# Splitting a tile's block-quantization chain in two and moving the next tile's front behind the second group

## The diff under test

`p2_chain` does the reduce and the constants for two groups at a time, and `p2_group` does what the loop body over the groups did. The first chain is emitted behind GELU 1, the second behind the next tile's front; GELU 3 and groups 0 and 1 are emitted ahead of that front, groups 2 and 3 behind the second chain.

```diff
+        def p2_chain(pair):
+            o = 64 * pair
+            h2 = hbuf.ap()[:, 2 * pair * D:(2 * pair + 2) * D].rearrange(
+                "p (b e) -> p b e", e=32)
+            S.op("vector", lambda E, v=h2, o_=o: E.tensor_reduce(
+                out=qa_amax[:, o_:o_ + 64], in_=v, axis=AXX, op=ALU.max,
+                apply_absolute_value=True), inc="VE")
+            S.wait_at("vector", "VE", S.c("VE"))
+            quant_consts(64, qa_amax[:, o:o + 64], qa_e[:, o:o + 64], qa_s0[:, o:o + 64],
+                         qa_s[:, o:o + 64], qa_m[:, o:o + 64], qa_eb[:, o:o + 64])
+
+        def p2_group(t, g):
...
         def p2_back(t, do_front):
             p2_gelu(t, 0)
...
             p2_fc1(t, 1)
             p2_gelu(t, 1)
+            S.wait_at("vector", "AE", ae_gmark[(t, 1)])
+            p2_chain(0)
             S.wait_at("tensor", "AE", ae_gmark[(t, 0)])
             p2_fc1(t, 2)
             p2_gelu(t, 2)
             S.wait_at("tensor", "AE", ae_gmark[(t, 1)])
             p2_fc1(t, 3)
+            p2_gelu(t, 3)
+            p2_group(t, 0)
+            p2_group(t, 1)
             if do_front:
                 p2_front(t + 1)
-            p2_gelu(t, 3)
-            ae_g3 = ae_gmark[(t, 3)]
-            S.wait_at("vector", "AE", ae_g3)
-            hh = hbuf.ap().rearrange("p (b e) -> p b e", e=32)
-            S.op("vector", lambda E, v=hh: E.tensor_reduce(
-                out=qa_amax[:, 0:128], in_=v, axis=AXX, op=ALU.max,
-                apply_absolute_value=True), inc="VE")
...
-            quant_consts(128, qa_amax[:, 0:128], qa_e[:, 0:128], qa_s0[:, 0:128],
-                         qa_s[:, 0:128], qa_m[:, 0:128], qa_eb[:, 0:128])
-            for g in range(4):
...
+            S.wait_at("vector", "AE", ae_gmark[(t, 3)])
+            p2_chain(1)
+            p2_group(t, 2)
+            p2_group(t, 3)
             w("vector", "PE")
```

More of the change, by code:

```diff
@@ L967, in build_nc @@
         ve_rmark = {}
+        def p2_chain(pair):
[9 more added lines that the diff above has]
+        def p2_group(t, g):
+            gs = g % 2
+            hg = hbuf.ap()[:, g * D:(g + 1) * D].rearrange("p (b e) -> p b e", e=32)
+            ebg = qa_eb.ap()[:, 32 * g:32 * g + 32].unsqueeze(2).broadcast_to([128, 32, 32])
+            qg = hqb.ap().rearrange("p (b e) -> p b e", e=32)
+            S.wait_at("vector", "PE", S.c("PE"))
+            quant_apply(hg, hg, qg, ebg)
+            S.wait_at("tensor", "VE", S.c("VE"))
+            if g == 0 and (t - 1) in ve_rmark:
+                S.wait_at("tensor", "VE", ve_rmark[t - 1])
+            transpose8(lambda j: hqb[:, 128 * j:128 * j + 128],
+                       lambda j0, jn, s_=gs: hqT.ap().rearrange(
+                           "p (j c) -> p j c", c=128)[:, 8 * s_ + j0:8 * s_ + j0 + jn, :],
+                       8, evac_eng="scalar", banks=[psE, psD])
+            for half in range(2):
+                cl = half * 512
+                for cj in range(8):
+                    c = 8 * g + cj
+                    S.op("tensor", lambda E, c_=c, cc=cl, cjj=cj, s_=gs: E.matmul(
+                        psC[:, cc:cc + 512],
+                        hqT[:, 1024 * s_ + 128 * cjj:1024 * s_ + 128 * cjj + 128],
+                        wpjTq[:, c_ * D + cc: c_ * D + cc + 512],
+                        start=(c_ == 0), stop=False))
+                if g == 3:
+                    S.op("tensor", lambda E, cc=cl: E.matmul(
+                        psC[:, cc:cc + 512], ones_row[0:1, :], bpj_r[0:1, cc:cc + 512],
+                        start=False, stop=True),
+                        inc="PE" if half == 1 else None)
         def p2_back(t, do_front):
@@ L989, in p2_back @@
-            ve_red = S.c("VE")
-            S.wait_at("vector", "VE", ve_red)
-            quant_consts(128, qa_amax[:, 0:128], qa_e[:, 0:128], qa_s0[:, 0:128],
-                         qa_s[:, 0:128], qa_m[:, 0:128], qa_eb[:, 0:128])
-            for g in range(4):
[L994 to L1020, removed]
```

## The computation

```python
def block_quant(v, m_bits, bk):              # blocks of 32, m_bits = 3
    vb = v.reshape(*lead, K // bk, bk)
    amax = jnp.max(jnp.abs(vb), axis=-1, keepdims=True)
    e = jnp.floor(jnp.log2(jnp.maximum(amax, tiny)))
    scale = jnp.exp2(e - m_bits)
    q = jnp.round(vb / scale) * scale
    ...
def lowprec_linear(x, w, b, m_bits, bk):
    return jnp.einsum('bsk,nk->bsn', block_quant(x), block_quant(w)) + b
x = x + attention(layernorm(x), ...)
h = lowprec_linear(layernorm(x), w_fc, b_fc, 3, 32)     # 1024 -> 4096
h = gelu(h)
x = x + lowprec_linear(h, w_proj, b_proj, 3, 32)        # 4096 -> 1024
```

## Where the time went without the edit

| | before |
|---|---|
| median of 3 runs | 2417.35 us (2416.85 to 2417.69) |
| profiled execution | 2418.55 us; span of its slowest core 2416.2 us |
| busy, whole span | PE 981.8, DVE 959.3, ACT 517.5, POOL 149.7 us |
| granted TensorE clock, mean of the eight cores' spans | 0.793 to 0.801 of full speed |
| one feed-forward tile, window 1903.5 to 1967.6 us | PE busy 35.90, DVE 25.94, ACT 16.32 us; granted clock 0.79 |
| that stretch, waits in total | PE transposes of hqb for DVE 256.0 us in 16 waits; PE transposes of xqb for DVE 120.4 us in 15 waits |

### Its profile

One profiled execution on the slowest core, in us unless ns is written; L12 is line 12 of the kernel. 1 busy time (PEld: TensorE's weight loads), 2 busy tenths in 40 slices (PEclk: granted clock), 3 DMA queues, 4 the chain that ended last, 5 costly groups with the idle time before them and its releaser, 6 DMA issues.

```text
span 2415.9 us, 17050 instructions; the slowest of 8 cores (2404.9 to 2416.2 us)
## 1 busy us (share of the span) xinstructions
PE 981.8 (41%) x5088; PEld 451.3 (19%) x5088; DVE 959.3 (40%) x1590; ACT 517.5 (21%) x900; POOL 149.7 (6%) x268
## 2 busy tenths in 40 slices
PE   1222122122223414424334355555556665555556
PEld 0110011111111202212112122222222222222222
DVE  5666666666410211213013244433333343344443
ACT  1111111111112212113023022222222222222221
POOL 1111110010001102002002000000000000000000
PEclk9999999999986556655665677777888888777778
DMA  3333333333143132142331200000000000000000
GB/s 79 79 78 70 79 78 96 82 92 87 35 104 61 27 104 52 35 99 40 93 57 26 69 1 18 18 18 18 18 18 18 18 18 18 18 18 18 4 15 18
DMA packets 69352, 114.39 MB, mean 47 GB/s; under 512 B 36480, under 2 KB 36496, under 8 KB 67216
## 3 DMA queue, kind: packets, MB, share of 16 engines
q1 hardware_dynamic: 49872, 75.55, 9.7%
q0 software_dynamic: 19392, 37.77, 9.7%
HBM read 134.29 MB, written 16.78 MB: 63 GB/s over the span
## 4 chain that ended last, share of the span: by engine, by line
PE 32%; DVE 26%; issue 15%; ACT 14%; DMA 9%; POOL 1%; DVEq 1%; ACTq 0%; SPq 0%; POOLq 0%
PE psC L1011 11%; PE psE L238 4%; DVE wstr L390 3%; DVE qa_amax L986 3%; DMA wbuf<-wq_in 3%; PE psA L942 2%; PE psA L946 2%; ACT hqT L246 2%; DVE bnscr L464 2%; DVE bnscr L466 2%; DMA xmid_scr<-xmid_t 2%; POOL ebuf L770 1%; DMA wbuf<-wo_in 1%; ACT wfcTq L246 1%; PE psB L942 1%
## 5 line engine op out<-in xcount | busy, mean ns | idle before, releaser
L1011 PE MATMUL psC<-wpjTq,hqT 128*128 128x512 bf16 x1024 | 261.6, 411 | 67.5 <-ACT hqT L246 67.5
L238 PE MATMUL psE<-ident,wqnat 128*128 128x128 bf16 x256 | 37.4, 300 | 424.5 <-DVE qa_e L343 397.2
L773 DVE TENSOR_REDUCE ssum<-ebuf 128x16 f32<-128x2048 bf16 x16 | 36.5, 2283 | 294.7 <-POOL ebuf L770 294.7
L1011 PEld LDWEIGHTS psC<-wpjTq,hqT 128*128 128x128 bf16 x1024 | 100.7, 104 | 205.2 <-issue 118.9
L238 PE MATMUL psE<-ident,hqb 128*128 128x128 bf16 x256 | 27.9, 239 | 256.2 <-DVE hqb L220 256.2
L217 DVE TENSOR_TENSOR hbuf<-hbuf,qa_eb 128x1024 f32<-128x1024 f32 x64 | 78.5, 1226 | 134.2 <-PE psD L238 131.4
L246 ACT ACTIVATE hqT<-psE 128x512 bf16<-128x512 f32 x64 | 38.3, 598 | 316.7 <-PE psE L238 316.7
L238 PEld LDWEIGHTS psE<-ident,wqnat 128*128 128x128 bf16 x256 | 22.2, 127 | 446.8 <-issue 446.8
L986 DVE TENSOR_REDUCE qa_amax<-hbuf 128x128 f32<-128x4096 f32 x16 | 70.7, 4420 | 83.3 <-ACT hbuf L963 83.3
L942 PE MATMUL psA<-wfcTq,xqfm 128*128 128x512 bf16 x256 | 98.3, 384 | 0.9 <-ACT xqfm L246 0.9
L946 PE MATMUL psA<-wfcTq,xqfm 128*128 128x512 bf16 x256 | 97.8, 382 | 0.0
(11 more groups left out here) (232 smaller groups left out, 1968.0 us busy)
## 6 DMA issues: line engine op xcount, KB each, us to landing
xsq<-xseq POOLq DMA_DIRECT2D x32, 512.0 KB, 5.4
wstr<-wfc_in SPq DMA_DIRECT2D x32, 512.0 KB, 3.7
wstr<-wpj_in SPq DMA_DIRECT2D x16, 1024.0 KB, 5.0
xring<-xown SPq DMA_DIRECT2D x16, 512.0 KB, 6.6
mexp<-mask_in SPq DMA_DIRECT2D x16, 512.0 KB, 6.4
wbuf<-wq_in POOLq DMA_DIRECT2D x8, 1024.0 KB, 8.2
wbuf<-wo_in POOLq DMA_DIRECT2D x8, 1024.0 KB, 8.2
xmid_scr<-xmid_t SPq DMA_DIRECT2D x16, 512.0 KB, 2.7
```

The lines of the kernel that those rows point to most:

```text
L238: E.matmul(d, s, ident[:, :], start=True, stop=True),
L1011: S.op("tensor", lambda E, c_=c, cc=cl, cjj=cj, s_=gs: E.matmul(psC[:, cc:cc + 512], hqT[:, 1024 * s_ + 128 * cjj:1024 * s_ + 128 * cjj + ...
```

## Measured

New time over old: 0.979, so faster.

The changed kernel takes 2365.97 us (median of 8 runs, 2364.72 to 2369.45), against 2417.33 us before: a ratio of 0.979, 95% interval 0.9779 to 0.980. It is 51 us faster; about 80 had been forecast, and the time lies 1 us above the range.

The account below looks back on a forecast made before the run. It took each feed-forward tile as nearly one serial loop of 64.81 us; 5.6 us saved over 15 tiles (84) plus about 5 gave 2330, or 2358 with group 0 at the low clock. Predicted 2337 us, likely 2314 to 2365.

Parts of the forecast that it names:

- Where the first chain goes: Ahead of group 0: GELU 1 ends at 9.4, half reduce 2.3, then 8.4 less about 0.5; group 0 transposes at 19.8 us.
- The new exposure: Between groups 1 and 2: front takes 10.9, ending at 37.4; second reduce and constants 8.7; group 2 transposes at 46.1 us.
- the last group: End of the tile: the last group takes about 6.0 us and the loop closes at about 59.2.
- group 0's pace: Group 1 follows group 0 by 5.2 us if the clock has not dropped in the 3.3 us gap.
- The likeliest case: Feed-forward tile with group 0 at 5.2 us: loop closes at about 59.2, saving 5.6 us a tile.
- the sum without a dropped clock: Whole kernel: 15 tiles give 84 us and the last tile about 5 more, making 2330 us.
- the lesser one: Group 0 also starts at the low clock: each tile loses 1.9 us of the saving, and the time is 2358 us.
- Group 2's price: Group 2, behind the second chain, pays 7.04 us, as group 0 did after its long idle time.
- The last tile: The last tile, which has no front, saves about 5 us more.
- The way to the other side: Groups 0, 1 and 3 throughout and group 2's second half at doubled matmul spacing: tile 71 us, time about 2510; slower 0.05.
- The table loads: GELU 2 and 3 wait for the first chain and reload a table, but end near 20.2, before group 0's copies.

## Looking back

### Why the prediction was right in direction and too large

The main cause of the measured 51 us is that group 0 no longer waits for a whole tile's reduce, constants and the next tile's front: its transposes come 19.75 us after the tile's first matmul instead of 41.45 (1944.92 less 1903.47 in the trace before). Of these 21.7 us a tile keeps 3.35. The front and the second chain now stand between groups 1 and 2 and cost 16.1 (21.29 us from one to the other instead of 5.17); group 2, which now starts at the low clock, costs 1.8 (6.98 instead of 5.16), and group 0, which started at the low clock before too, 0.5 (7.46 instead of 6.92).

*Where the first chain goes.* The prediction added the half reduce and the shorter constants to the end of GELU 1 and put group 0 at 19.8 us. The trace shows 19.75; the terms as they are given (9.4, 2.3, 8.4 less 0.5) add up to 19.6.

*Neither part alone.* With the new order but one reduce over all four groups the kernel took 2446.5 us (1.1% slower than before), with the split but the old order 2413.92 (0.2% faster). Without the split the early groups have no constants to start with; without the move they have constants and wait for the front. Hiding one chain is worth little while another ends later at the same wait.

*The new exposure.* The prediction priced the front and the second chain between groups 1 and 2 at 21.1 us (from 25.0 to 46.1) and they measured 21.29; the last group cost about 6.0, as said. So the exposed front takes most of what group 0 wins, as forecast, but it is not why the gain fell short: this stretch is as long as forecast, and it kept its length (21.32) when unused matmuls made group 0 faster.

*The step that failed: group 0's pace.* The likeliest case gave group 0 5.2 us "if the clock has not dropped in this 3.3 us gap". It had dropped: in the tile traced the granted clock was 0.94 in the wait and 0.50 in the 1.9 us behind it, and group 0 took 7.46 us in the mean. These 2.3 us pass whole into the tile, because the front's logarithm is behind group 1's copies in ScalarE's order, and are what separates 61.5 us a tile from the forecast 59.2. With fourteen unused matmuls in that wait the clock stayed at 1.00, group 0 took 5.16 us and the kernel 2337.77 us, a ratio of 0.9664 to the time before against 0.979 for the change itself; the same matmuls placed after group 1 gave 2363.68 us (0.9771), no gain worth the name. That the filled kernel lands on the predicted 2337 is luck: the sum without a dropped clock was 2330, and 2337 lies between that and the 2358 with it. The prediction had this case, but as the lesser one and at 1.9 us a tile (2358 us): the term was both given the wrong odds and mis-sized. At 2.3 us for 15 tiles the same sum gives about 2365. The 1.9 was the difference between a group after the 16 us wait (7.04) and one at full speed; after the shorter wait the clock came back later within the group. Two windows, the first from the kernel before, 4.9 us behind the start of group 0's transposes, the second from the kernel after, 6.0 us behind it, each hold the rise to 1.00:

```profile
1949.80:1950.80 1.00, 1.00 (x5) 0.45 (x4) 0.00 (x0) 0.00 (x0) 0.00 (x0) 0.77 0.00 0
1963.00:1964.00 1.00, 1.00 (x5) 0.40 (x4) 0.00 (x0) 0.00 (x0) 0.00 (x0) 0.79 0.00 0
```

*Group 2's price.* The forecast gave it the same 7.04 us, and it took 6.98 in the mean. That is partly luck: the price came from a group after a 16 us wait and was too low for group 0; with group 0's wait filled, group 2 took 7.47.

*The last tile.* Forecast to save 5 us, it saved 2.9 (54.16 to 51.26 us between the last two residual additions): it has the same low clock at group 0 (7.98 us) and at group 2 (7.86 us).

*The way to the other side* was that the clock stays low through groups 0, 1 and 3 (2510 us). It did not: in the tile traced groups 1 and 3 and all fc1 matmuls run at 1.00, and the clock was back before groups 0 and 2 had ended.

The Trainium skill, TensorE: Matmul & The Clock Gate, section "Part 1: The HAM clock gate", says that "the default state is throttled, and activity releases the throttle"; the 0.94, 0.50 and 1.00 in the windows around group 0 agree.

*The table loads.* A tile has four of them before and after. One now stands behind the first chain, ahead of GELU 2 and 3 (1.28 us in the trace); these end at 1957.25, 0.46 us before group 0's copies can start, so it costs nothing. The Trainium skill, ScalarE: Activation LUTs, section "What ACT_TABLE_LOAD costs", gives 1283 ns for the load, which agrees, and a drain of about 1380 ns beside it. Of that drain these rows show nothing: the load for the front's logarithm begins 0.02 us after the copy ahead of it ends (1966.15 to 1966.17), and the activation 0.02 us after the load.

What stays open: why group 2 takes about 7 us in some tiles and about 8 in others of the same kernel (with group 0's wait filled, 6.67 to 8.09 us, mostly in turn) was not tried apart. It weighs half a microsecond a tile. Filling the wait ahead of group 2 was seen only in a last tile, where the group took 5.16 us instead of 7.86; for the tiles with a front it was not run.

### What to carry to other kernels

Where two chains end at one wait, price hiding either of them alone before crediting the gain to one: here the new order alone made the time 1.1% longer and the split alone 0.2% shorter, both together 2.1% shorter. When a change turns a long TensorE wait into several shorter ones, give each new wait its own clock state, from a row with a wait of that length or at the lower level, and then follow who stands behind the slowed matmuls in another engine's program order. A cheap test is to fill the wait with unused matmuls and to put the same matmuls elsewhere as a control.

### What the runs showed of the hardware

In the tile traced, a wait of only 3.31 us between two busy stretches was followed by the half clock (0.50), after 16 us of fc1 matmuls at 1.00; in all 16 tiles group 0 behind that wait took 6.55 to 7.98 us, against 5.16 with the wait filled. The waits of 1.1 us inside a group left the clock at 1.00. A group that starts at the low clock is not equally dear: from its transposes to the next it took 6.9 us in the mean after the 16 us wait of the kernel before, and 7.5 after the 3.3 us wait. Shorter idle time before it did not mean a cheaper start.

The fall need not come in the wait itself. In the last tile the transposes behind a 3.66 us wait still ran at the full pace (four in 0.38 us, against 0.58 in the tile traced), the clock was 0.82 in the microsecond from 2328.00 and 0.50 from 2329.00 on, and group 0 took 7.98 us, the most of all tiles.
